# Layer 0 attention: probabilities turned in 32x32 blocks by VectorE, values multiplied in 32-row tiles

## The edit

The order of work is now a step per head and query tile (192 steps, twelve for each of 16 head pairs).

- Queries and keys are projected so that each head stands twice, on rows 0 to 63 and 64 to 127; a step's scores are one head's, the first half of the keys on the upper rows, the second on the lower.
- VectorE turns the probabilities, SBUF to SBUF, in 32x32 blocks. Block row i of the result holds the queries of rows 32i to 32i+31, with 32 keys of one block on its partitions.
- The values of a pair are copied by 16 DMAs to `vrep`, so that each of the four groups of 32 rows has all 24 key blocks. Values are then multiplied in tiles of 32 rows by 64 columns: 192 matmuls for a pair, in steps 2 to 7 of the next pair, with four rings (both `turn`, both `accs`) held meanwhile.
- The reciprocal sums are turned by matmuls against the identity, six query tiles at a time.
- The buffers move: layer 2's two large weights and layer 3's `sh1` are loaded after layer 0, and all eight experts of layer 0 (four before) are loaded after its attention.

```diff
-        p0 = part(4 * TP, 2, 2, TP)
-        pT0 = part(4 * TP).rearrange("p (u j c) -> p u j c", u=2, j=2 * NT)
+        qT, kT = part(4 * TP, 2, 2, TP), part(2 * TP, 2, 2, HALF)
+        p0 = part(2 * TP, 2, TP)
+        pT0 = part(4 * NT * TP).rearrange("p (m x t c) -> p m x t c", m=2, x=2, t=NT)
+        vrep = attn2_w[:, 0:KB * P].rearrange("p (c j n) -> p c j n", c=4, j=NT)
...
 @block.tensor
+                for j in range(2):
+                    if kind == "q":
+                        ins = mm(ring.t[DH0 * j:DH0 * j + DH0, 0:HALF], W["wq"][:, head], xs(b, i % 2 * HALF, HALF))
+                    if kind == "k":
+                        ins = mm(ring.t[DH0 * j:DH0 * j + DH0, 0:HALF], W["wk"][:, head], xs(b, j * SC, HALF))
...
+                ring = wide[g % 2]
+                opened(ring)
+                for j in range(2):
+                    ins = mm(ring.t[:, j, 0:SC], qT[DH0 * j:DH0 * j + DH0, n % 2, x, t * P:(t + 1) * P],
+                             kT[DH0 * j:DH0 * j + DH0, n % 2, x, 0:SC])
+                filled(ring, ins, ("S0", g))
...
+                for kb in range(k * PER, (k + 1) * PER):
+                    j, c = divmod(kb, 4)
+                    for i, ring in enumerate(rings):
+                        rows = slice(32 * i, 32 * i + 32)
+                        for x in range(2):
+                            ins = mm(ring.t[DH0 * x:DH0 * x + DH0, 0:NT * 32],
+                                     vrep[rows, c, j, DH0 * x:DH0 * x + DH0],
+                                     pT0[rows, n % 2, x, :, 32 * kb:32 * kb + 32], kb == 0, kb == KB - 1)
...
+            for g in range(N0):
+                n, r = divmod(g, HALVES)
+                scores(g)
+                if r == 0:
+                    for i in range(2):
+                        project0(n, "v", i, accs[i])
+                if r == 1 and n:
+                    scale_turn(n - 1)
+                if BURST <= r < BURST + 6 and n:
+                    values(n - 1, r - BURST)
+                if 8 <= r < 10 and n + 1 < NPAIR:
+                    for i in range(2):
+                        project0(n + 1, "q", 2 * (r - 8) + i, turn[i])
+                if r == 10 and n + 1 < NPAIR:
+                    for i in range(2):
+                        project0(n + 1, "k", i, turn[i])
+                for b, i in out_jobs(g):
                     out_proj(b, i)
...
 @block.sync
-            late = {"L0": 4, "L1": 5, "L2": 3, "L3": 0}
+            late = {"L0": 8, "L1": 5, "L2": 3, "L3": 0}
...
+                for c in range(4):
+                    for i in range(4):
+                        sp.dma_start(vrep[32 * i:32 * i + 32, c, :, :], v0[n % 2][32 * c:32 * c + 32, :, :])\
+                          .then_inc(vrep_in, 16)
...
 @block.vector
-            def probs_turned(u, q):
-                see("T0", u, q)
-                dve.tensor_copy(flat(pT0[:, u % 2, 4 * q:4 * q + 4, :]), turn[q].t[:, :]).then_inc(turn[q].free, 1)
+            def probs_turned(g):
+                n, r = divmod(g, HALVES)
+                moved("S0", g)
+                dve.transpose(pT0[:, n % 2, r % 2, r // 2, :], p0[:, g % 2, :]).then_inc(turned0, 1)
...
+            for g in range(N0):
+                n, r = divmod(g, HALVES)
+                see("S0", g)
+                dve.tensor_reduce(nm0[:, n % 2, r:r + 1], wide[g % 2].t[:, :, 0:SC], AX.XY, ALU.max,
+                                  negate=True).then_inc(max_ready, 1)
+                if r == 8 and n:
+                    scaled_values(n - 1)
+                if g:
+                    probs_turned(g - 1)
```

More of the change, by code:

```diff
@@ L59, in norm_count, with side0, side_jobs @@
     return NORMS.index((stage, b)) + 1
-SIDE = {"A0": ((6, 7, 8, 9, 10), (12, 13, 14))}
 PAIRS = H0 // 2
-UNITS = NT * PAIRS
-N0 = B * UNITS
+HALVES = 2 * NT
+NPAIR = B * PAIRS
+N0 = NPAIR * HALVES
+KB = TP // 32
+BURST = 2
+PER = KB // 6
+def side0(g):
+    n, r = divmod(g, HALVES)
+    jobs = []
+    for q in range(1, B):
+        m = PAIRS * (q - 1) + 2
+        jobs += [(0, "A0", q, m, 3), (1, "A0", q, m, 6), (2, "A0", q, m + 1, 0)]
+    for q in range(B - 1):
+        m = PAIRS * (q + 1) + 1
+        jobs += [(0, "F0", q, m, 3), (1, "F0", q, m, 6), (2, "F0", q, m, 11), (3, "F0", q, m + 1, 11), (4, "F0", q, m + 2, 11)]
+    return [(phase, what, q) for phase, what, q, m, at in jobs if (m, at) == (n, r)]
 STREAM = {"A1": ((9, 10, 11), (1, 2, 4)), "A2": ((3, 4, 6, 7, 8), (0, 1, 2)), "A3": ((3, 4, 6), (2, 3, 4))}
 PROJECT = NT - 1
-def side_jobs(stage, b, s):
+def side_jobs(stage, s):
+    if stage == "A0":
+        return side0(s)
     jobs = []
[L79 to L84, removed]
+    steps_f, steps_a = STREAM[stage]
+    todo = [(steps_a, stage, q, s - (q - 1) * NT) for q in range(1, B)]
+    todo += [(steps_f, "F" + stage[1], q, s - (q + 1) * NT) for q in range(B - 1)]
     for steps, what, q, at in todo:
@@ L195, in build @@
         nm = sb("nm", [P, 2, 8])
-        ssum = sb("ssum", [P, 2, 8])
-        rs = sb("rs", [P, 2, 8])
+        ssum = sb("ssum", [P, 2, 2])
+        rs = sb("rs", [P, 2, 1])
         rs2 = sb("rs2", [P, 4, 2])
@@ L315, in build @@
         b2_in = {k: sem("b2_in_" + k) for k in ("L0", "L2")}
+        turned0 = sem("turned0")
+        vrep_in = sem("vrep_in")
         xs_out = sem("xs_out")
@@ L377, in build @@
         )
+        late_list = (group("attn2", [(W[k][:], a[k]) for k in ("wvT2", "wo2")])
+                     + group("mix3", [(W["sh1"][:], a["sh1"])]))
         N1 = a["ei"].shape[0]
@@ L399, in chunks, with out_jobs, burst_rings @@
             return [(k, list(batch_tiles(m, b))) for k in range(m.k) for b in range(B) if len(batch_tiles(m, b))]
[L401 to L409, removed]
+        def out_jobs(g):
+            n, r = divmod(g, HALVES)
+            b = n // PAIRS - 1
+            return [(b, i) for i in range(3) if n % PAIRS == 0 and b >= 0 and r == 9 + i]
+        def burst_rings():
+            return [turn[0], turn[1], accs[0], accs[1]]
+        n_loads = {k: 16 * sum(g == k for g, _, _ in load_list + late_list) for k in loaded}
         block = ctx.enter_context(nc.Block())
@@ L478, in logits_turn, with side_turns @@
                 filled(turn[0], ins, (stage, "lg", q))
-            def side_turns(stage, b, s):
-                for phase, what, q in side_jobs(stage, b, s):
+            def side_turns(stage, s):
+                for phase, what, q in side_jobs(stage, s):
                     if phase == 2:
@@ L520, in _, with project0 @@
             pe.wait_ge(loaded["mix0"], n_loads["mix0"])
-            def project0(n, i, ring):
+            def project0(n, kind, i, ring):
                 b, hp = divmod(n, PAIRS)
-                if i == 0 and hp == 0:
+                if (kind, i) == ("q", 0) and hp == 0:
                     turned("A0", b)
                 opened(ring)
[L527 to L530, removed]
-                    for j in range(3):
-                        ins = mm(ring.t[:, j * P:(j + 1) * P], xs(b, (3 * half + j) * P, P), W["wv"][:, cols])
-                filled(ring, ins, ("P0", n, i))
@@ L535, in scores @@
[L535 to L541, removed]
-                for half in range(2):
[L543 to L553, removed]
-                opened(ring)
[L555 to L590, removed]
+                head = slice(hp * P + (i // 2) * DH0, hp * P + (i // 2 + 1) * DH0) if kind == "q" else \
+                    slice(hp * P + i * DH0, hp * P + (i + 1) * DH0)
@@ new lines, in project0, with scores @@
+                filled(ring, ins, ("P0" + kind, n, i))
+            def scores(g):
+                n, r = divmod(g, HALVES)
+                t, x = divmod(r, 2)
+                if r < 2:
+                    moved("P0q", n, 2 * x)
+                    moved("P0q", n, 2 * x + 1)
+                    moved("P0k", n, x)
+                ring = wide[g % 2]
[4 more added lines that the diff above has]
+                filled(ring, ins, ("S0", g))
@@ new lines, in values @@
+            def values(n, k):
+                rings = burst_rings()
+                if k == 0:
+                    pe.wait_ge(vrep_in, 256 * (n + 1))
+                    pe.wait_ge(turned0, HALVES * (n + 1))
+                    for ring in rings:
+                        opened(ring)
+                for kb in range(k * PER, (k + 1) * PER):
[6 more added lines that the diff above has]
+                                     pT0[rows, n % 2, x, :, 32 * kb:32 * kb + 32], kb == 0, kb == KB - 1)
+                        if kb == KB - 1:
+                            filled(ring, ins, ("O0", n, i))
@@ new lines, in scale_turn @@
+            def scale_turn(n):
+                from_dve()
+                for half in range(2):
+                    opened(turn[half])
+                    for j in range(3):
+                        for x in range(2):
+                            r = 2 * (3 * half + j) + x
+                            ins = mm(turn[half].t[DH0 * x:DH0 * x + DH0, j * P:(j + 1) * P],
```

(155 more changed lines are left out.)

90 lines of the change are left out of this document (25 added, 65 removed).

## The program it belongs to

```python
q = hidden @ w_q; k = hidden @ w_k; v = hidden @ w_v     # [4, 746, 512], 8 heads of 64
s = einsum('qhd,khd->qhk', q / sqrt(64), k)
e = exp(s - max(s))                                      # over the keys
out = einsum('khf,qhk->qhf', v, e) / e.sum(-1)
h = h + out @ w_out + b_out
```

## Where the time went without the edit

| | before |
|---|---|
| median of 3 runs | 1859.5 us (1858.94 to 1863.88) |
| profiled execution, time and span | 1861.96 us, 1860.2 us |
| busy share of the span: PE, DVE, ACT, POOL | 82%, 58%, 44%, 25% |
| window 270 to 370 us (layer 0 attention): PE, DVE, ACT busy | 99.75, 59.51, 53.54 us |
| window 610 to 650 us (routing of layer 0): PE, DVE busy | 15.19, 23.10 us |
| mean granted TensorE clock | 0.908; 1.00 from 70 to 610 us |
| copies of turned probabilities on DVE (L1829) | 192 of 681 ns |

### Its profile

The page is one execution under the profiler, slowest core; times in us unless marked ns, Lnnn a source line. Parts: engine busy times, 40 slices in busy tenths (PEclk is TensorE's granted clock), DMA queues, the critical chain, the costliest instruction groups (busy, mean ns, idle before and its releaser), DMA issues. The chain is left out here.

```text
span 1860.2 us, 34953 instructions
## 1 busy us (share of the span) xinstructions
PE 1521.6 (82%) x12224; PEld 1147.9 (62%) x12224; DVE 1076.2 (58%) x2955; ACT 812.2 (44%) x2041; POOL 458.0 (25%) x453
## 2 busy tenths in 40 slices
PE   3999999999999495898576885599365687989896
PEld 2667767767767394666473653499344544678854
DVE  2565665665666543765535876655365522568857
ACT  1555555555555062655123562255132222278811
POOL 3000000000000154310342100255464004334374
PEclk8999999999999697999696998599676898899998
DMA  8000000000000221010325001023113200012211
GB/s 215 10 1 2 4 6 1 1 10 2 1 10 2 73 67 33 15 47 12 84 55 178 11 9 52 25 71 69 37 34 95 67 1 1 7 42 61 53 53 50
DMA packets 84765, 72.84 MB, mean 39 GB/s; under 512 B 13815, under 2 KB 72488, under 8 KB 84086
## 3 DMA queue, kind: packets, MB, share of 16 engines
q1 hardware_dynamic: 74677, 50.27, 9.5%
q0 software_dynamic: 9920, 20.34, 4.7%
HBM read 52.26 MB, written 18.31 MB: 38 GB/s over the span
## 5 line engine op out<-in xcount | busy, mean ns | idle before, releaser
L442 PE MATMUL accs<-shared 128*64 128x128 f32 (+5 forms) x5066 | 422.8, 271 | 61.1 <-DVE shared L1998 47.2
L442 PEld LDWEIGHTS accs<-shared 128*64 128x64 f32 (+3 forms) x5066 | 375.8, 156 | 90.1 <-issue 61.5
L442 PE MATMUL wide<-shared 128*128 128x128 f32 (+2 forms) x3104 | 406.2, 352 | 30.1 <-ACT shared L1349 16.8
L442 PEld LDWEIGHTS wide<-shared 128*128 128x128 f32 (+2 forms) x3104 | 279.4, 179 | 118.4 <-issue 46.5
L1349 ACT ACTIVATE shared<-wide,nm 128x746 f32<-128x746 f32 x240 | 209.8, 880 | 220.6 <-DVE nm L1851 188.0
L1851 DVE TENSOR_REDUCE nm<-wide 128x1 f32<-128x746 f32 x192 | 170.4, 929 | 196.6 <-PE wide L442 196.6
L1229 POOL TENSOR_TENSOR rstd<-ve,nhalf 128x6 f32<-128x6 f32 x35 | 47.0, 1342 | 862.2 <-DVE ve L1731 849.9
L1205 POOL DMA_INDIRECT shared<-xs,idx x172 | 176.6, 1027 | 284.0 <-PE turn L690 147.2
L1349 ACT ACTIVATE shared<-wide,shared 128x128 f32<-128x128 f32 x564 | 158.4, 378 | 102.1 <-PE wide L442 69.5
L1349 ACT ACTIVATE shared<-turn 128x384 f32<-128x384 f32 (+3 forms) x318 | 158.6, 507 | 97.8 <-PE turn L557 48.8
L557 PE MATMUL turn<-ident,shared 128*128 128x128 f32 x1152 | 167.5, 281 | 2.5 <-DVE shared L1829 1.3
(11 more groups left out here) (304 smaller groups left out, 2008.4 us busy)
## 6 DMA issues: line engine op xcount, KB each, us to landing
ys<-shared SPq DMA_DIRECT2D x172, 64.0 KB, 1.5
shared<-in_L2w SPq DMA_DIRECT2D x32, 256.0 KB, 5.6
xs<-xn SPq DMA_DIRECT2D x14, 384.0 KB, 2.7
shared<-in_L3w SPq DMA_DIRECT2D x20, 256.0 KB, 5.7
shared<-in_L0w SPq DMA_DIRECT2D x16, 256.0 KB, 4.4
shared<-in_L1w SPq DMA_DIRECT2D x16, 256.0 KB, 4.6
shared<-xs,idx POOLq DMA_INDIRECT x172
w_sh<-in_sh SPq DMA_DIRECT2D x1, 2304.0 KB
```

The source lines that it names most:

```text
L442: return pe.matmul(o, l, r, start=start, stop=stop)
```

## On the chip

Run time went down by 2.2%.

The kernel with the change takes 1820.77 us (median of 4 runs, 1819.13 to 1822.44), the kernel before 1860.59 us beside it. The ratio is 0.9781, with a 95% interval of 0.9768 to 0.9793: 40.7 us faster.

The account below looks back on a forecast made before the run. It took TensorE to bound layer 0's attention, about 545 us; 31 us a pair, some 495 for 16, plus one exposed burst and a few us of weights, was put at net some 45 us: 1812 us, between 1765 and 1865.

Parts of the forecast that it names:

- TensorE bounds the stage, and relief there shortens it: Layer 0's attention: TensorE busy 99.75 of 100 us shown, the stage about 545 us; taking transposes off TensorE shortens it.
- relief of 155 us for the transposes: Transposes leaving TensorE in layer 0's attention: 1.02 and 0.59 us a unit (two heads, 128 queries), 96 times.
- Values at 30 ns a record, 11.5 us a pair, 40 us more: Small-tile value products on TensorE: 384 records a head pair, 11.5 us where six units took 9.1, 40 us more overall.
- Scores at 0.73 us a head: One head's scores on TensorE, within a step with values: 0.73 + 1.9 = 2.65 us.
- VectorE's transpose at 0.85 us: One 128x768 transpose a step on VectorE, lower bound 665 ns; with the 929 ns maximum, 1.8 us a step.
- The feared 1.7 us: Strongest way to slower: VectorE's 4-byte transpose takes 1.7 us, every step 2.65, kernel ends near 1880; slower overall had chance 0.18.
- 64 ns a record for the values: Value products at the pace of the earlier kernel's 64-column tiles; claimed to slow the kernel as much as the 1.7 us transpose.
- Steps with projections at 2.4 us, 31 us a pair, 495 us in all: Layer 0's attention steps: 2.65 us with values, 2.4 with projections, the rest VectorE's 1.9 or more; 16 pairs.
- One exposed burst of values at the end, and some us for weights: net 45 us: Stage end: last pair's values exposed, eight experts' weights loading afterwards for a few us; net gain some 45 us.

## Review

### Why the prediction was right on the direction and close on the size

The forecast was 1812 us, between 1765 and 1865, and faster with a chance of 0.77; measured were 1820.8 us, 40.7 us (ratio 0.9781, interval 0.9768 to 0.9793) under the kernel before. The mechanism was right; that the number came close owes much to luck, as the parts below show. In what follows the loop is the attention from its first to its last maximum, a step one head and one tile of queries, twelve to a pair of heads, a burst the products of a pair's values, spread over six steps of the next pair, and a ring a PSUM buffer that is written again once it was read.

**Main cause.** TensorE bound the attention of layer 0 (busy for 540.0 of 545.7 us of the loop), and its 1152 transposes were about a quarter of that. With the transposes moved to VectorE alone (their copies out of PSUM gone with them, the rest of the order as before, and the attention's values not the reference's, since the products took the blocks as they lay), the kernel was 86.3 us faster. The rest of the change, which makes 32x32 blocks usable, gives 45.6 us of it back, and 40.7 us remain. Of these 45.6 us, 30.0 came back when the second head's queries were left out and the scaling of finished values was put ahead of a maximum in VectorE's order. The remaining part fits the exposed end of the stage, where the last pair's values stand alone: 26.5 us after the last maximum, 13.1 with the transposes moved alone. That part was not tested.

**TensorE bounds the stage, and relief there shortens it.** Right. But relief of 155 us for the transposes was too much: with them alone gone, TensorE's busy time in the loop fell by 136 us, and the loop by 81.3, since the chain from scores over maxima and exponentials to the next scores then set the pace.

**Values at 30 ns a record, 11.5 us a pair, 40 us more.** Wrong in size, and the largest such error. The pace was taken from layer 1's tiles of the same shape, 32 records in 1.10 us. But those had 128 columns where the new products have 192, and only four of them start together where the new order has eight: 0.109 us for four records there, 0.163 us for eight here, 20 ns a record. A pair's values took 8.9 us, no more than before. A step with values took 2.31 us, not 2.65. The row should have been scaled by columns and by tiles at work, which gives 20 ns; the two corrections go opposite ways.

**Scores at 0.73 us a head.** Missed by the forecast: 0.73 is half of what two heads took in one go (1.46 us). Alone, followed by other tiles, one head's scores took 0.83 us. Over 192 steps that is an estimate of 19 us more of TensorE's work, a good part of the 37.7 us by which its busy time in the loop exceeds that of the run with the transposes moved alone.

**VectorE's transpose at 0.85 us.** It took 0.966 us, but overlapped its neighbours: a step of one maximum and one transpose took 1.74 us, under the 1.8 to 1.9 forecast. It hardly mattered: with half of each transpose left out, 64 us less for VectorE, the kernel gained 8.4 us. The feared 1.7 us, twice the 0.85 and in no row, did not come. Nor did 64 ns a record for the values, which was said to do the same as that; by the forecast's own numbers it would have done far more, 384 x 34 ns = 13 us a pair, some 209 us in all, and not an end near 1880.

**Steps with projections at 2.4 us, 31 us a pair, 495 us in all.** The loop took 493.8 us, but by luck. The parts named make only 29.3 us a pair (six steps with values at 2.65, four with projections at 2.4, two at 1.9); the rest of the 31 is a margin with no name. In the trace 75 of the 90 steps with values came out 0.34 us lower and the first of each six mostly higher, by up to 0.6, about 20 us less in all. In their place stood waits that the forecast did not have. The ninth step of a pair took 3.6 us or more, with up to 1.7 us of TensorE waiting for VectorE to free the rings that the values had held, 20.8 us in all; another 9.3 us went into waiting for ScalarE's copy of the reciprocals before the values. With the scaling moved ahead of the maximum the kernel gained 11.0 us. In three pairs two steps with an output projection beside two projection rings took 4.25 us each.

**One exposed burst of values at the end, and some us for weights: net 45 us.** This is the step that failed. The forecast's own terms were 545 us before, 495 us after, 11.5 us of burst and a few us of weights: 36 us, not 45 or the 48 behind 1812. Added rightly they give about 1824 us, close to the 1820.8 measured, and that too by the errors above that cancel. Of the two small terms, the end cost 10.1 us more than before (26.5 against 16.4 us), part of it because TensorE was granted only the 1.2 GHz level from 542.58 to 556.23 us, which began in the last pair's scores (TensorE busy for 1.23 of the 4 us from 538 to 542) and ran on through a wait of 3.75 us. The later loading of eight experts' weights cost nothing that shows: from the end of the stage to the first gather 30.5 us passed before (612.5 to 643.0) and 30.4 us after (570.6 to 601.0), and to the marker behind the experts of layer 0 98.7 and 98.9 us.

### What to carry to other kernels

When work is taken off a full engine, the gain ends where the next limit stands, and the data layout that the other engine gives has a price of its own: count the extra products and, above all, how long a burst holds the rings that the next stage needs. Look in the new order for an instruction that frees a buffer but stands behind one that waits for later work; here moving it ahead gave 11 us with no work changed. When a pace is taken from a row, look at how many columns its products have and how many tiles are at work at once, and scale by both. And add up the terms of a forecast once more before giving it: the terms here were better than their sum.

### What the runs showed of the hardware

- Products in tiles of 32 rows by 64 columns, f32, with 192 columns of moving data start eight together, each eight 0.163 us after the last: 20 ns a record, while each runs 0.34 us. In layer 1, with 128 columns, four start together, each four 0.109 us after the last: 27 ns a record. Both are 0.85 ns a column for a group, so the columns cost in full, and eight tiles at work make a record cheaper than four.
- The scores of one head (two tiles of 64 rows, 373 columns) took 0.83 us when other tiles followed, those of two heads in one go 1.46 us.
- A VectorE transpose of 128x768 f32 in 32x32 blocks, SBUF to SBUF, takes 966 ns, one of 128x384 takes 568 ns. A maximum and a transpose in turn took 1.74 us a step, less than the sum of their times.
- TensorE's granted clock fell from 1.00 to 0.50 at 542.58 us, after it had been busy for 1.23 of the 4 us from 538 to 542, and was 1.00 again from 556.23 us, when it had been busy for 3.69 of the 4 us from 552.
- Two small causes in neighbouring steps were worth more together than apart: 11.0 and 11.3 us alone, 30.0 us together.
